# Two-layer transformer on one core: where VectorE quantizes the MLP weights, when the last query stores are waited for, and which engine copies the layer-1 values

### Which function is being tuned?

```python
xn = ln(x)
x = x + gated_attention(xn) + rwkv_channel_mix(xn)   # layer 0
xn = ln(x)
x = x + mla_attention(xn) + fp4_mlp(xn)              # layer 1

# gated_attention: 16 heads of 8; scores * head_gate[b, h]; the gates come from the mean of xn over the sequence
xm = xn.mean(axis=1)
policy_w = softmax(gelu(xm @ sw1.T + sb1) @ sw2.T + sb2)
gates = softmax(einsum('bpc,phc->bph', gelu(einsum('bd,pcd->bpc', xm, pw1) + pb1), pw2) + pb2)
head_gates = einsum('bp,bph->bh', policy_w, gates)

# rwkv_channel_mix: xr, xk are mixes of a token and the one before it
out = sigmoid(xr @ W_r.T) * (square(relu(xk @ W_k.T)) @ W_v.T)

# fp4_mlp: weights and activations are quantized in blocks of 16
def fp4_linear(x, w): return quant_dequant(x) @ quant_dequant(w).T
h = silu(fp4_linear(x, w_gate)) * fp4_linear(x, w_up);  out = fp4_linear(h, w_down)
```

### What does the change do?

The weights' quantization starts before the gate chain: parts 1 and 2 stand before the copy of the mean, part 3 before the gate logits, part 4 before the gate softmax, part 5 before the gate scales, and parts 6 and 7 in the turns of sequences 2 and 3. The turns of sequences 4 to 7 have none. The buffers `qp` and `kp` now outlive the first stage; it preloads two quads instead of four, and no longer waits for the last stores to land. Attention's queue loads quads 2 and 3 first, and waits for the stores of sequences 6 and 7 just ahead of the loads that read them. In the layer-1 front the copy of the values moves from ScalarE to VectorE, ahead of the third gate product.

```diff
+FIRST = 2
 PRELOADED = 4
...
-                        for m in range(PRELOADED):
+                        for m in range(FIRST):
                             load_quad(sp, m, q_img, k_img, qm, kh, qk_in)
                     if n >= 2:
                         sp.wait_ge(s["q_split"], n - 1)
                         store_q(sp, q_img, n - 2, qp[:, n % 2, :, :], q_stored[stored_by(n - 2)])
                 sp.wait_ge(s["late_in"], 96)
-                for e in range(2):
-                    sp.wait_ge(q_stored[e], stored_count(NB - 2 + e) + STORED)
-                    sp.wait_ge(k_stored[e], stored_count(NB - 2 + e) + STORED)
...
                 add_projected()
-                line.settle()
+                quantize_weights(1)
+                quantize_weights(2)
                 dve.wait_ge(s["mean_ready"], 1)
...
                 split_k(0)
+                quantize_weights(3)
                 for n in range(1, NB + 1):
                     if n == 1:
                         gate_logits()
                     gate_mix(n - 1)
                     if n < NB:
                         if n == 1:
+                            quantize_weights(4)
                             gate_softmax()
                         rest_k(n)
-                        quantize_weights(n)
                         if n == 1:
+                            quantize_weights(5)
                             gate_scales()
+                        if n in (2, 3):
+                            quantize_weights(n + 4)
                         if n + 1 < NB:
                             mixes(n + 1)
                         split_k(n)
...
+                if layer == 0:
+                    for m in range(FIRST, PRELOADED):
+                        load_quad(sp, m, q_img, k_img, qm, kh, qk_in)
                 place_max(0)
                 for q in range(QUADS):
...
+                        n = q // 4 + 1
+                        if q % 4 == 0 and n >= NB - 2:
+                            for stored_to in late_stores:
+                                sp.wait_ge(stored_to[stored_by(n)], stored_count(n) + STORED)
                         load_quad(sp, q + PRELOADED, q_img, k_img, qm, kh, qk_in)
...
-                def copy_values(m):
-                    act.wait_ge(s["v_mm"], m + 1)
-                    nc.scalar.activation(v_all[:, m, :], ps_lv[:, :], ACT.Identity).then_inc(s["v_ready"], 1)
...
                         silu(n + 1, 2)
-                        copy_values(n + 1)
                         if n + 2 < NB:
                             copy_xt(n + 2)
...
+                def copy_values(m):
+                    dve.wait_ge(s["v_mm"], m + 1)
+                    nc.vector.tensor_copy(v_all[:, m, :], ps_lv[:, :]).then_inc(s["v_ready"], 1)
...
                     if here:
                         add_h(n)
                     if ahead:
+                        copy_values(n + 1)
                         gated(n + 1, 2)
```

More of the change, by code:

```diff
@@ L101, in build @@
         half = sb("half", [P, NB * TT, 6])
+        qp, kp = sb("qp", [P, 2, 3, T], BF16), sb("kp", [P, 2, 3, T], BF16)
         qk_in = [sem(f"qk_in{i}") for i in range(IMAGES)]
@@ L109, in build @@
         stats = sem("e_stats")
+        q_stored, k_stored = [[sem(f"c_{k}_stored{e}") for e in range(3)] for k in "qk"]
         layer0_front(nc, sem, a, x, ones, ident, tri, identb, amask, kh, rowb, colb, w0, w1, nlater, gpos, wy, wsc,
-                     v_all, later, q_img, k_img, qm, qk_in, half, rot, wkv, bkv, wv)
+                     v_all, later, q_img, k_img, qm, qk_in, half, rot, wkv, bkv, wv, qp, kp, q_stored, k_stored)
         attention(nc, sem, 0, x, qm, kh, ident, identb, amask, w0[:, 3, :], gpos, nlater, v_all, later,
-                  q_img, k_img, ones, qk_in, rowb, signals, half, stats, out)
+                  q_img, k_img, ones, qk_in, rowb, signals, half, stats, out, (q_stored, k_stored))
         layer_norm_stats(nc, sem, half, stats, rstd, shift)
@@ L116, in build @@
         attention(nc, sem, 1, x, qm, kh, ident, identb, amask, w1[:, 4, :], gpos, nlater, v_all, later,
-                  q_img, k_img, ones, qk_in, rowb, signals, half, stats, out)
+                  q_img, k_img, ones, qk_in, rowb, signals, half, stats, out, ())
 def layer_norm_stats(nc, sem, half, stats, rstd, shift):
@@ L193, in layer0_front @@
 def layer0_front(nc, sem, a, x, ones, ident, tri, identb, amask, kh, rowb, colb, w0, w1, nlater, gpos, wy, wsc,
-                 v_all, later, q_img, k_img, qm, qk_in, half, rot, wkv, bkv, wv):
+                 v_all, later, q_img, k_img, qm, qk_in, half, rot, wkv, bkv, wv, qp, kp, q_stored, k_stored):
     DH = D // 2
@@ L222, in layer0_front @@
         qrest, krest = sb("qrest", [P, T]), sb("krest", [P, T])
-        qp, kp = sb("qp", [P, 2, 3, T], BF16), sb("kp", [P, 2, 3, T], BF16)
         r, kr, ka = sb("r", [P, T]), sb("kr", [P, T]), sb("ka", [P, T])
@@ L235, in layer0_front @@
         s = {k: sem("c_" + k) for k in names}
-        q_stored, k_stored = [[sem(f"c_{k}_stored{e}") for e in range(3)] for k in "qk"]
         x_in = [sem(f"c_x_in{b}") for b in range(NB)]
@@ L791, in attention @@
 def attention(nc, sem, layer, x, qm, kh, ident, identb, amask, wo, gpos, nlater, v_all, later, q_img, k_img, ones, qk_in, rowb, s,
-              half, stats, out):
+              half, stats, out, late_stores):
     L = f"a{layer}_"
```

### What did one profiled run look like?

How to read it: one execution, slowest core, us unless ns; L and a number is a source line. 1 busy time by engine, 2 the same in 40 slices (tenths; PEclk the granted TensorE clock), 3 DMA queues, 4 the chain that set the end, 5 groups by cost and what they waited for, 6 DMA issues and landing times. The chain is left out here.

```text
span 873.7 us, 23179 instructions
## 1 busy us (share of the span) xinstructions
PE 713.4 (82%) x9365; PEld 371.7 (43%) x9365; DVE 691.1 (79%) x1006; ACT 538.6 (62%) x822; POOL 432.1 (49%) x947
## 2 busy tenths in 40 slices
PE   3798617999999999967877777775699999999997
PEld 2565402444444444433344444444244444444443
DVE  5579728989888998755898888965888888888881
ACT  2677404777777777855564545541377777777775
POOL 2146534667666756622443444432256555655662
PEclk9999955999999999978798989877589999999998
DMA  7034460122222222000221201241022212222210
GB/s 218 37 109 145 169 193 24 55 58 59 58 58 58 58 59 57 4 1 1 72 73 72 73 13 61 73 145 72 21 58 59 70 44 66 70 70 58 70 34 26
DMA packets 62650, 59.48 MB, mean 68 GB/s; under 512 B 10160, under 2 KB 57808, under 8 KB 62544
## 3 DMA queue, kind: packets, MB, share of 16 engines
q1 hardware_dynamic: 61680, 56.95, 20.8%
q10 hardware_dynamic: 864, 1.05, 0.4%
HBM read 29.92 MB, written 27.26 MB: 65 GB/s over the span
## 5 line engine op out<-in xcount | busy, mean ns | idle before, releaser
L978 DVE TENSOR_REDUCE a_nmax<-a_ring 128x2 f32<-128x1024 f32 (+3 forms) x448 | 393.9, 913 | 44.7 <-PE a_ring L861 37.8
L1064 ACT ACTIVATE a_probs<-a_ring 128x1024 f32<-128x1024 f32 x320 | 325.6, 1021 | 104.2 <-PE a_ring L878 101.7
L1154 POOL TENSOR_SCALAR_AFFINE_SELECT a_probs<-a_probs 128x256 f32<-128x256 f32 (+1 forms) x448 | 190.4, 439 | 152.7 <-ACT a_probs L1064 152.0
L894 PE MATMUL a_ps_o<-a_probs,a_vh 128*25 128x256 f32 (+2 forms) x2560 | 189.7, 389 | 0.0
L849 PE MATMUL a_ring<-kh,qm 48*64 48x512 bf16 (+3 forms) x2048 | 135.1, 319 | 40.1 <-PEq L238 16.7
L878 PE MATMUL a_ring<-qm,kh 51*64 51x512 bf16 (+3 forms) x2048 | 135.0, 319 | 7.9 <-DMA qm<-a_nrows 6.3
L878 PEld LDWEIGHTS a_ring<-qm,kh 51*64 51x64 bf16 x2048 | 42.8, 105 | 110.3 <-issue 63.1
L849 PEld LDWEIGHTS a_ring<-kh,qm 48*64 48x64 bf16 x2048 | 53.1, 109 | 79.2 <-ACT a_probs L1064 30.6
L861 PE MATMUL a_ring<-amask,identb 64*64 64x128 bf16 (+2 forms) x1280 | 86.2, 239 | 0.0
L894 PEld LDWEIGHTS a_ps_o<-a_probs,a_vh 128*25 128x25 f32 x2560 | 53.9, 103 | 59.1 <-POOL a_probs L1154 17.1
L1458 ACT ACTIVATE f_act_g<-f_ps_g 128x352 f32<-128x352 f32 x32 | 14.8, 463 | 61.3 <-PE f_ps_u L1338 61.3
(11 more groups left out here) (233 smaller groups left out, 1163.8 us busy)
## 6 DMA issues: line engine op xcount, KB each, us to landing
kh<-k_img SPq DMA_DIRECT2D x128, 96.0 KB, 2.2
qm<-q_img SPq DMA_DIRECT2D x128, 96.0 KB, 2.2
k_img<-c_kp SPq DMA_DIRECT2D x8, 384.0 KB, 2.4
q_img<-c_qp SPq DMA_DIRECT2D x8, 384.0 KB, 3.3
q_img<-f_qp SPq DMA_DIRECT2D x8, 384.0 KB, 2.6
k_img<-f_kp SPq DMA_DIRECT2D x8, 384.0 KB, 3.1
x<-in_x SPq DMA_DIRECT2D x8, 256.0 KB, 7.4
k_img<-c_kp SPq DMA_DIRECT2D x8, 256.0 KB, 2.7
```

The costliest lines, as they stand in the source:

```text
L894: last = nc.tensor.matmul(ps_o[32 * k:32 * k + OW + VW, c0:c1], vh[:, j, 8 * (m // 2 % 2) + 2 * k + m % 2, :], probs[:, m % 2, v, r, c0 + ...
L978: nc.vector.tensor_reduce(out, ins, AX.X, ALU.max, negate=True).then_inc(s["a_reduced"], 1)
L1064: nc.scalar.activation(probs[:, m % 2, v, :, :].rearrange("p r t -> p (r t)"), ring[:, SLOT["b", g], :, :].rearrange("p r t -> p (r t)"), ...
L1154: nc.gpsimd.affine_select(diagonal, diagonal, [[0, diagonal.shape[1]], [1, P]], ALU.is_ge, 0.0, base=0, channel_multiplier=-1).then_inc(s[ ...
```

### How long did it take before?

| | |
|---|---|
| median of 3 runs | 875.32 us (873.12 to 875.49) |
| the profiled execution's own time | 875.39 us |
| its span in the profile | 873.7 us |
| busy: TensorE, VectorE, ScalarE, GpSimd | 82%, 79%, 62%, 49% |
| first matmul of attention, layer 0 | 125.57 us after the start |
| ScalarE's copy of the layer-1 values | 0.59 us |
| VectorE's turn in the layer-1 front, first gate product (520.08) to first gate product (545.09) | 25.01 us |

### What happened to the run time?

The kernel now needs 1.7% less time.

The changed kernel takes 858.73 us (855.5 to 861.82, 4 runs) where the kernel before takes 874.22 us on the same chip; the ratio is 0.9826, 95% interval 0.9803 to 0.9849. The profiled execution took 855.5 us, the fastest of the four, with a span of 853.8 us against 873.7 us. Where the two spans part is read from three events: attention's first matmul, VectorE's first gate product in the layer-1 front, and the clearing of the output bank with which the second attention begins.

A forecast was written before the change was run, and what follows sets the result against it. Three stretches were taken to change, each with its own limit: layer-0 turns, the last stores before attention, and the layer-1 gate chain. The sum was 875.3 - 2.4 - 6.1 + 4.0 = 870.8, say 871 us, range 867 to 874.5.

The forecast's parts named there:

- both terms ahead of attention: Layer-0 front and end of its stage: about 2.4 us less from moving quantization, 6.1 us less from earlier last stores.
- The term of the layer-1 front: Layer-1 front: copying the values on VectorE instead of ScalarE was to cost 4.0 us more over seven turns.
- the copy, some 0.6 us, moves from slack onto the chain ... over seven turns that is 4.0 us more: Layer-1 front: VectorE has no idle time before the third gate product, so the copy lengthens the chain to the next quantization.
- The late stores: End of the first stage: two fewer quads ahead and no wait for landing start attention near 119.5, 6.1 us earlier.
- The quantization out of four turns: Layer-0 front: 0.7 us back in each of turns 4 to 6, 0.9 in turn 7, 0.6 lost in turn 2.
- The mechanism was the one foreseen: Layer-0 front: quantization itself hidden; it slows GpSimd's addition (1.42 us against 0.46), which then runs longer into VectorE's mixes.
- the gate chain, which was to hide its parts: Gate chain before the layer-0 turns: the quantization parts put into it were to fit its idle times.

### Why was the prediction wrong?

The forecast was 871 us (867 to 874.5), faster by 4.1 us against its base of 875.3; it became 858.7 us, 15.5 us under the 874.2 of the kernel before. The direction and both terms ahead of attention held. The term of the layer-1 front had the wrong sign: 4.0 us more were forecast, and in the profiled executions that stage took 10.8 us less.

- **Main cause.** The copy of the layer-1 values on VectorE instead of ScalarE shortened that stage from 210.3 to 199.5 us in the profiled executions; alone, in the kernel before, it brought 874.6 to 864.6 us, and put back alone in the changed kernel it cost 6.8 us (865.5). What went with it is where TensorE runs at 1.2 GHz. Before, that came in nearly every turn at the transposes of the quantized input and the projections after them (granted clock 0.70 over 5.6 us), on the path to the first gate tile: 5.28 us from GpSimd's dequantization to ScalarE's silu, and 6.4 in every other turn. With the copy moved it came mostly at the latent and the first projections of the next turn (0.67 over 5.1 us), which have time, and the same way took 3.65 us. Of the 1.64 us by which a turn of 25.01 us and one of 23.37 differ, 1.63 lie there. That this clock was the price of the turn is shown apart from the copy: with the copy left on ScalarE and three matmuls that nothing reads keeping TensorE busy ahead of those transposes, the clock stayed at 1.00 from the third turn on and turns took 23.4 us too; the stage took 200.6 us, the kernel 858.7.
- **The step that failed: "the copy, some 0.6 us, moves from slack onto the chain ... over seven turns that is 4.0 us more".** (Seven times the measured 0.59 is 4.1.) The copy cost the turn nothing. VectorE had no idle time at the third gate product, but its next long step, a subtraction, ended some 1.5 us after GpSimd's addition with the copy ahead of it and without it; it only took 1.66 us instead of 2.26, having started later. GpSimd's dequantization hangs on it, and a scaling step of VectorE ended 0.04 us after that, taking 0.19 us instead of 1.05. From the second gate product to the end of this step it took 8.69 us in both kernels, though the fourth product came 0.84 us later. So the copy filled time in which VectorE would have been held beside GpSimd; a row without idle time ahead of it didn't show that. At full clock throughout, with the matmuls that nothing reads, turns took 23.4 us whichever engine copied.
- **What the sum left out.** It had no term for TensorE's clock, which made the whole gain of the stage. The rows that the step rested on were VectorE's and ScalarE's. TensorE's, with four projections of one form taking 1.98 us in one place and 3.10 us in another, were in the same trace and would have shown that the turn held 1.6 us of lower clock on its path. That the copy's move would take it off the path could not be read from them.
- **The late stores, forecast at 6.1 us, brought 5.8.** With the stores alone changed the kernel took 868.85 us against 874.61. Attention no longer waits for four quads issued ahead and for the landing.
- **The quantization out of four turns, forecast at 2.4 us net, brought 2.4 in the trace, in part by luck.** The mechanism was the one foreseen, GpSimd's addition at 0.45 us instead of 1.42 beside the quantization. But turns 4 to 7 lost 0.87, 0.96, 0.97 and 0.95 us, 0.75 more than forecast, turn 2 grew by 0.80 instead of 0.6, and the gate chain, which was to hide its parts, took 0.5 us more: a step of the gate softmax beside GpSimd's addition went from 0.22 to 0.81 us. The errors cancel. At the end of the stage only 1.9 us of it are left (the last scaling of queries at 110.12 instead of 112.02), since ahead of the gate chain the first key projection ran at the lower clock in that trace (2.07 us instead of 1.12). The times don't price this part by itself: with both the stores and the quantization changed and the copy on ScalarE the kernel took 865.49 us, 3.4 us under the stores alone, but in these two traces only 0.4 us of the difference stand ahead of attention. 2.8 lie between there and the first gate product of the layer-1 front, where the first latent and projections took 1.04 and 1.98 us in the one and 1.91 and 3.40 us in the other.
- **The gains don't add up.** 9.1 us without the copy's move and 10.0 us for the move alone make 19.1; the whole change gives 15.5 by the medians and 19.9 in its profiled execution, the fastest of its four. Nor do the matmuls that nothing reads: they took the kernel before to 858.74 us and left the changed kernel at 858.77. The granted clocks can account for a part of that second case (0.935 to 0.942 in three of the four runs of the one, 0.923 to 0.930 in the other), but don't explain the spread of the changed kernel itself, whose slowest run (861.82 us) has 0.921 and its fastest (855.5) 0.922. What differs there stays open.
- **What stays open.** That VectorE is later at the third gate product doesn't decide by itself where the clock falls: a kernel in which both engines copied had that delay, and the same 2.0 us wait of TensorE, and took 875.4 us with the lower clock at the old place. So the link from the copy to the place of the lower clock is shown by moving the copy both ways, but how it comes about isn't. The Trainium skill ("TensorE: Matmul & The Clock Gate", section "What's actually happening") says that the monitor which sets the clock looks through a window that runs freely and doesn't start anew with a kernel; that the place should then hang on more than the wait in front of it agrees with these two runs, but none of them shows the window.

### What carries over to other kernels?

Before pricing a move on VectorE or ScalarE, compare like matmuls of TensorE within the turn: here one form at two lengths (1.98 and 3.10 us) marked the stretch of lower clock, and whether that lay on the path decided more than a 0.6 us copy. Where it falls was not to be steered by a wait alone; matmuls of no use in the wait ahead of the path removed it, and shortened the stage by 9.7 us in the trace, nearly as much as the copy's move. Steps of VectorE beside GpSimd must not be priced at the durations they had before the move: look whether they end with GpSimd's, for then a step put ahead of them can be free.

### What was not expected of the hardware?

- The lower clock came behind waits of TensorE of only 1.8 to 2.4 us, in turns of 25 us in which it was busy for some 18.5 us, in nearly every turn, and the full clock was back within the same turn.
- The same matmuls behind nearly the same wait (2.00 and 1.99 us, for VectorE's third gate product) met the lower clock in one kernel and not in the other.
- A scaling of 128x32 elements on VectorE took 1.05 us when it started well within GpSimd's dequantization and 0.19 us when it started 0.15 us before that one's end; it ended 0.04 us after it both times.
